# Loading routed experts by matrix (w1, w3, w2) instead of by row block, with a wait in front of each product

**Profile.** The page is one execution under the profiler, slowest core; times in us unless marked ns, Lnnn a source line. Parts: engine busy times, 40 slices in busy tenths (PEclk is TensorE's granted clock), DMA queues, the critical chain, the costliest instruction groups (busy, mean ns, idle before and its releaser), DMA issues.

```text
span 1219.9 us, 22494 instructions
## 1 busy us (share of the span) xinstructions
PE 1147.4 (94%) x6538; PEld 986.3 (81%) x6539; DVE 576.9 (47%) x1453; ACT 373.8 (31%) x940; POOL 392.9 (32%) x533
## 2 busy tenths in 40 slices
PE   8999999999999999975799999999889999999865
PEld 7868888888888888855688888888778888888754
DVE  0356666666666666679333333333223333333312
ACT  2234444444444444424221221221111221221201
POOL 1132322223333232323243343343233443343321
PEclk9999999999999999997899999999989999999978
DMA  9315555555555555549883333334943333333782
GB/s 339 138 62 199 188 194 192 195 183 181 181 181 181 194 196 195 189 171 347 253 244 60 69 60 61 69 61 90 354 90 66 69 58 62 69 60 60 218 246 27
DMA packets 51975, 184.59 MB, mean 151 GB/s; under 512 B 6900, under 2 KB 11508, under 8 KB 44150
## 3 DMA queue, kind: packets, MB, share of 16 engines
q1 hardware_dynamic: 36086, 147.13, 35.0%
q0 software_dynamic: 15872, 37.24, 16.7%
HBM read 102.52 MB, written 81.79 MB: 151 GB/s over the span
## 4 chain that ended last, share of the span: by engine, by line
PE 84%; DMA 8%; DVE 4%; issue 2%; SPq 1%; POOL 1%; ACT 0%; DVEq 0%; POOLq 0%; ACTq 0%
PE bank L1098 16%; PE bank L1099 15%; PE bank L1102 15%; PE bank L1116 11%; PE bank L1120 5%; DMA ring<-expert_parts 3%; PE bank L1108 3%; PE bank L1065 3%; DMA rows_out<-acc,s_idx 3%; PE bank L1262 2%; PE bank L1151 2%; PE bank L1121 2%; PE bank L1117 2%; PE bank L1196 2%; DMA h<-xn_rows,g_idx 2%; PE bank L1145 2%
## 5 line engine op out<-in xcount | busy, mean ns | idle before, releaser
L1098 PE MATMUL bank<-ring,xnT_hl 128*128 x560 | 213.2, 381 | 14.3 <-DMA ring<-expert_parts 11.9
L1099 PE MATMUL bank<-ring,xnT_hl 128*128 x560 | 205.2, 366 | 0.0
L539 POOL DMA_INDIRECT rows_out<-acc,s_idx x70 | 112.3, 1604 | 215.8 <-DVE acc L1005 215.8
L474 POOL TENSOR_TENSOR blk_hl<-cutting,blk_hl 128x1408 fp32r<-128x1408 f32 x32 | 103.0, 3218 | 208.5 <-ACT blk_hl L634 208.5
L692 ACT ACTIVATE hT_hl<-bank 128x512 fp32r<-128x512 f32 x70 | 42.0, 600 | 360.8 <-PE bank L1109 360.8
L1102 PE MATMUL bank<-ring,xnT_hl 128*128 x560 | 136.6, 366 | 0.0
L1014 DVE TENSOR_TENSOR hT_hl<-bank,hT_hl 128x512 fp32r<-128x512 f32 x70 | 48.4, 691 | 182.2 <-ACT hT_hl L692 182.2
L1098 PEld LDWEIGHTS bank<-ring,xnT_hl 128*128 128x128 f32 x560 | 106.8, 191 | 26.3 <-issue 17.4
L1116 PE MATMUL bank<-ring,hT_hl 128*128 x420 | 117.4, 416 | 2.1 <-issue 1.3
L1099 PEld LDWEIGHTS bank<-ring,xnT_hl 128*128 128x128 f32 x560 | 106.8, 191 | 8.6
L1102 PEld LDWEIGHTS bank<-ring,xnT_hl 128*128 128x128 f32 x560 | 106.3, 190 | 7.2
(11 more groups left out here) (242 smaller groups left out, 2182.9 us busy)
## 6 DMA issues: line engine op xcount, KB each, us to landing
expert_parts<-blk_hl SPq DMA_DIRECT2D x32, 1408.0 KB, 5.8
ring<-expert_parts SPq DMA_DIRECT2D x24, 1408.0 KB, 8.8
cutting<-in_wpack SPq DMA_DIRECT2D x32, 704.0 KB, 7.5
xn_rows<-xn SPq DMA_DIRECT2D x32, 256.0 KB, 5.2
rows_out<-acc SPq DMA_DIRECT2D x32, 256.0 KB, 4.3
ring<-expert_parts SPq DMA_DIRECT2D x8, 704.0 KB, 8.0
ring<-expert_parts SPq DMA_DIRECT2D x16, 224.0 KB, 8.6
fold<-in_WqT SPq DMA_DIRECT2D x3, 1024.0 KB, 8.9
```

What stands on the lines that cost most here:

```text
L474: nc.gpsimd.tensor_tensor(blk_hl[:, 1, :], blk_raw, part(blk_hl, 0), ALU.subtract).then_inc(c_lo, 1)
L539: pool.indirect_dma_start(out=out[:, :], out_offset=bass.IndirectOffsetOnAxis(ap=s_idx[:, 0:1], axis=0), in_=y_sb[:], in_offset=None, comp ...
L1098: MM(dst, x[0], w[0], start=start and n == 0, stop=False)
L1099: MM(dst, x[0], w[1], start=False, stop=False)
```

**Starting point.**

| | before |
|---|---|
| median of 3 runs | 1221.49 us (1217.22 to 1223.75) |
| profiled execution: its own time / span | 1221.6 us / 1219.9 us |
| mean granted TensorE clock | 0.972 |
| PE busy / PEld busy | 1147.4 us (94%) / 986.3 us (81%) |
| DVE / ACT / POOL busy | 576.9 / 373.8 / 392.9 us |
| `ring<-expert_parts`, whole row blocks | 24 of 1408 KB, 8.8 us each to landing |

**Reference program.**

```python
def _L0_ffn_ref(x, gate_w, w1, w2, w3, sw1, sw2, sw3, expert_bias):
    BS, SLEN, DIM, HID, E, TOPK = (4, 512, 512, 448, 8, 2)
    bs, slen, dim = x.shape
    T = bs * slen
    xf = x.reshape(T, dim)
    scores = jax.nn.softmax((xf @ gate_w).astype(jnp.float32), axis=-1)
    _, sel = jax.lax.top_k(scores + expert_bias[None, :], TOPK)
    top_scores = jnp.take_along_axis(scores, sel, axis=1)
    flat_sel = sel.reshape(-1)
    counts = jnp.bincount(flat_sel, length=E).astype(jnp.int32)
    order = jnp.argsort(flat_sel, stable=True)
    top_scores_sorted = top_scores.reshape(-1)[order]
    token_idx = order // TOPK
    routed_in = xf[token_idx] * top_scores_sorted[:, None]
    h = jax.nn.silu(jax.lax.ragged_dot(routed_in, w1, counts)) * jax.lax.ragged_dot(routed_in, w3, counts)
    routed_out = jax.lax.ragged_dot(h, w2, counts)
    out = jax.nn.silu(xf @ sw1) * (xf @ sw3) @ sw2
    out = out.at[token_idx].add(routed_out)
    return out.reshape(bs, slen, dim)
h = _L0_tok_ref(x, L0_tok_W, L0_tok_b)          # patches of 128 samples, stride 64, to 512 channels: 64 x 63 tokens
h = h + _L0_attn_ref(_layernorm(h, axis=-1), ...)   # 3 heads, each over all 512 channels
h = h + _L0_ffn_ref(_layernorm(h, axis=-1), ...)
```

**Patch.** Each matrix of an expert gets a semaphore of its own. SyncE loads w1 (four transfers, high and low part together), then w3 (four), then w2 (five), and between the transfers of one matrix it waits for nothing; before matrix m of expert e it waits for matrix m of expert e - 1. A row of a transfer is then two runs of 448 or 512 words, in place of one run of 2816. TensorE waits for w1 at the head of a tile, for w3 ahead of the products with w3, and for w2 ahead of the products with w2, where it reads the number of the previous tile's expert once more.

```diff
--- before.py
+++ after.py
@@ -38,7 +38,7 @@
 assert CHUNKS == TILES
 W_WORDS = KT * BLK
 RING_PLACES = 4
-EXPERT_DMAS = (2, 5)
+MATRIX_DMAS = (KT, KT, KT + 1)
 GW = HID + EXPERTS
 
 
@@ -240,7 +240,7 @@
         c_hi, c_lo = sem("c_hi"), sem("c_lo")
         w_hi, w_lo = sem("w_hi"), sem("w_lo")
         s_F, w_Fh, w_F = sem("s_F"), sem("w_Fh"), sem("w_F")
-        s_expert = [sem(f"s_expert{b}") for b in range(2)]
+        s_expert = [sem(f"s_expert_w{m}") for m in (1, 3, 2)]
         s_zrow, s_xnst, s_accst = sem("s_zrow"), sem("s_xnst"), sem("s_accst")
         s_gather, s_scatter = [sem(f"s_gather{c}") for c in range(2)], sem("s_scatter")
         s_issue = sem("s_issue")
@@ -358,27 +358,27 @@
             sp.wait_ge(s_cut, 16 * CHUNKS)
 
 
-            def load_expert(e):
-
+            def load_matrix(e, m):
+
+                if e > 0:
+                    sp.wait_ge(s_expert[m], 16 * MATRIX_DMAS[m] * e)
                 for k in range(KT):
-                    b = k % 2
-                    before = 16 * EXPERT_DMAS[b] * e + (16 if k >= 2 else 0)
-                    if before > 0:
-                        sp.wait_ge(s_expert[b], before)
                     o = (e % RING_PLACES) * PLACE + k * 2 * BLK
                     src = parts_dram[e * KT + k]
-
-                    def part_in(p0, p1, to, a, n):
-                        sp.dma_start(ring[p0:p1, o + to:o + to + n].bitcast(f32), src[p0:p1, a:a + n]).then_inc(
-                            s_expert[b], 16)
-                    if k < FULL:
-                        part_in(0, P, 0, 0, 2 * BLK)
+                    if m < 2 or k < FULL:
+                        a, n = m * HID, (HID, HID, DIM)[m]
+                        sp.dma_start(ring[:, o:o + 2 * BLK].bitcast(f32).rearrange("p (h w) -> p h w", h=2)[:, :, a:a + n],
+                                     src.rearrange("p (h w) -> p h w", h=2)[:, :, a:a + n]).then_inc(s_expert[m], 16)
                     else:
 
-                        part_in(0, REST, 0, 0, 2 * BLK)
-                        part_in(REST, P, 0, 0, 2 * HID)
-                        part_in(REST, P, 2 * HID, BLK + 2 * HID, DIM)
-                        part_in(REST, P, BLK, BLK, 2 * HID)
+                        to = o + 2 * HID
+                        for p0, p1, a in ((0, REST, 2 * HID), (REST, P, BLK + 2 * HID)):
+                            sp.dma_start(ring[p0:p1, to:to + DIM].bitcast(f32), src[p0:p1, a:a + DIM]).then_inc(
+                                s_expert[m], 16)
+
+            def load_expert(e):
+                for m in range(3):
+                    load_matrix(e, m)
 
             load_expert(0)
             load_expert(1)
@@ -1278,26 +1278,33 @@
                 transpose_channels(bank[3], ract).then_inc(R["e_htps"], 1)
 
             def down(j, place):
+                weights_in(2, expert_of(j))
                 pe.wait_ge(R["e_htsb"], j + 1)
                 pe.wait_ge(R["e_ysb"], j)
                 down_products(bank[4], rhT_hl, lambda k, m: weights(place, k, 2 * HID, DIM)[m],
                               lambda: pe.wait_ge(R["e_hlo"], j + 1)).then_inc(R["e_yps"], 1)
 
+            def expert_of(j):
+                return pe.value_load(tile_expert[0:1, bass.ds(j, 1)], min_val=0, max_val=EXPERTS - 1)
+
+            def weights_in(m, e):
+                pe.wait_ge(s_expert[m], 16 * MATRIX_DMAS[m] * (e + 1))
+
             def place_of(j):
                 return pe.value_load(tile_place[0:1, bass.ds(j, 1)], min_val=0, max_val=RING_PLACES - 1)
 
             def slot_tile(t, c, before=True, after=True):
                 j = 2 * t + c
-                e = pe.value_load(tile_expert[0:1, bass.ds(j, 1)], min_val=0, max_val=EXPERTS - 1)
+                e = expert_of(j)
                 place = place_of(j)
-                for b in range(2):
-                    pe.wait_ge(s_expert[b], 16 * EXPERT_DMAS[b] * (e + 1))
+                weights_in(0, e)
                 pe.wait_ge(R["e_xsb"], j + 1)
                 if before:
                     pe.wait_ge(R["e_act"], j)
                 up(j, place, 0, bank[1], R["e_h1ps"])
                 if before:
                     transpose_hidden(j - 1)
+                weights_in(1, e)
                 up(j, place, HID, bank[2], R["e_h3ps"])
                 if after:
                     transpose_rows(t + c, 1 - c)
```

**After the run.** Change in run time: -1.8%.

| | before | after |
|---|---|---|
| median | 1220.36 us (1217.22 to 1223.75, 4 runs) | 1199.80 us (1198.22 to 1201.52, 4 runs) |
| ratio after/before, 95% interval | | 0.982 (0.9801 to 0.9838) |
| profiled execution: its own time / span | 1221.6 / 1219.9 us | 1200.56 / 1198.7 us |
| mean granted TensorE clock | 0.972 | 0.982 |

The kernel became 20.6 us faster, 1.8%. The prediction had 1210 us and a range of 1203 to 1221 us: the direction was right, the gain came out almost twice as large, and the time lies outside the range. (The median before is now that of four runs; the fourth took 1219.23 us.)

A forecast was written before the change was run, and what follows sets the result against it. The prediction took TensorE to set the pace in the stage of the 70 slot tiles. Its last-burst terms, -11.5 - 2.2 + 1 + 1 = -11.7 us, led to 1210 us, with a range of 1203 to 1221 us.

The forecast's parts named there:

- The step that failed: Bursts before the last: change less, same bytes still compete with gathers; shorter runs and more transfers may shift 3 us either way.
- a sum that came out right by luck: Last burst, experts 6 and 7: -11.5 - 2.2 + 1 + 1 = -11.7 us, all on the path to the end.
- The first term: Last burst: TensorE's 11.54 us standstill until the whole of expert 7 lands goes away, -11.5 us.
- before TensorE is free: Last burst: w1 of expert 7 is in by about 1170 us, TensorE ends expert 6 at 1172.3 us.
- The clock term: Behind the gap ahead of expert 7: products at the lower clock, 4.64 against 2.42 us; without it -2.2 us.
- The two terms of 1 us: Last burst: TensorE waits about 1 us for w3; the last tile's gather, wanted earlier, takes back another 1 us.
- The way to end slower that did not happen: Each of 70 tiles: extra register load and wait open 0.25 us gaps, 17.5 us, 1227 us; slower by over 0.5%: chance 0.13.

The follow-up runs named there:

- the other one with long runs: The kernel before, its runs of 11264 bytes kept, without the wait that allows only two row blocks under way: 1223.88 us, ratio 1.0013.

**Why the prediction was right in its direction and wrong in its size.**

**The main cause.** The weights of the routed experts are loaded in three bursts of two experts each beside the slot tiles, whose rows GpSimd gathers and scatters by small DMAs. The change has two effects there of similar size, and the prediction had only the second in its sum. Loading by matrix cuts each row of a load from one run of 11264 bytes into runs of 1792 and 2048 bytes, and the small gathers and scatters of the slot tiles get through beside the loads: a gather into `h` in the second burst lands in 6.7 us in place of 10.7 us, and TensorE no longer stands still for its rows. The kernel before with its loads cut into such short runs, and the order by row block and the wait for the whole expert kept, took 1208.5 us, beside 1222.2 us for the kernel before on the same chip. Waiting by matrix lets TensorE start on the last expert before the rest of it has landed: with the wait for the whole expert put back into the changed kernel it took 1211.1 us, against 1199.8 us with the wait by matrix. In the spans of the profiled executions the 21.2 us are 12.8 us for the new loads (1219.9 to 1207.1 us) and 8.4 us for the new wait (1207.1 to 1198.7 us). The medians divide it about evenly: 0.9907 of the time before with the new loads alone, 0.982 with both.

**The step that failed.** The prediction said that the bursts of loads other than the last would change by at most 3 us either way, and put nothing for them in its sum, since the same bytes still compete with the gathers. The time up to the last burst fell by 9.3 us: 2.2 us up to the start of the second burst and 7.1 us from there to the third. The bytes were the same but for 2% (5376 in place of 5504 KB for an expert), and so was the rate, 301 against 297 GB/s in 45 us at the second burst (850 to 895 us in both kernels). But contention is not settled by bytes alone. TensorE's idle time there was 45 - 38.35 = 6.65 us, and most of it stood in the trace of before as waits of 1.59 and 4.50 us for gathered rows, with a granted clock of 0.92 over the stretch; after, the clock is 1.00 and TensorE has 2.02 us left idle. The prediction did not set side by side how long a gather into `h` took beside the loads (10.7 us) and away from them (3.5 us), and that pair was in the trace of before.

**What in the loads does it.** Putting more long row blocks under way at once did not help (1223.9 us; gathers into `h` in the second burst of 11.8 us). Cutting the runs with the order by row block kept did (1208.5 us, 7.0 us). Runs of half the length lie between (1214.7 us, 7.5 us), with the same bytes as before. Shorter runs also meant smaller and more transfers in these kernels (7 for an expert, 11 with half runs, 13 with short ones), and no run kept one and changed the other; what speaks for the run is what was moved while the 128 rows of one gather were. The loads had 135 packets in that time before, 160 with half runs and 155 after, so about one for each row; but one took 0.40, 0.19 and 0.08 us, and the 128 rows needed 4.6, 3.2 and 2.0 us. Over 16 DMA engines 128 rows are 8 each (an estimate, as the trace does not tell the engines apart), and 8 x (0.40 - 0.08) = 2.6 us is the whole difference of 4.6 and 2.0 us. The other 1.4 us of 10.7 - 6.7 = 4.0 us lie before the first and behind the last row, and their cause stays open. The Trainium skill, "DMA: Bandwidth & Descriptors", section "Queues, rings and completion order", says that each DMA engine takes turns between the queues that have work for it, packet by packet. The traces agree in that the two queues got about equal numbers of rows through, and in that a gather into `h` takes longer with longer runs (6.7, 7.5, 10.7 us) and changes little with how many transfers are queued (10.7 and 11.8 us); no run here shows how many rows went into one turn.

**What the short runs did not cost.** Loads in short runs might have been slower. They were not: 301 against 297 GB/s over the second burst, although the packets of the whole execution rose from 51975 to 71175. The "Specifications" table of the same page of the Trainium skill ("DMA: Bandwidth & Descriptors") puts the least transfer for full rate at 512 bytes; the runs here, 1792 bytes and more, agree with it.

**The last burst: a sum that came out right by luck.** The prediction had -11.5 us for the gap in which TensorE waited for expert 7, -2.2 us for the lower clock behind it, and +1 us each for a short wait for w3 and for the last gather: -11.7 us. Measured from the start of the burst to the end it was -11.9 us. The first term was about right, for a reason that shifted: counted from the start of the burst, the first product with expert 7 came after 30.8 us in place of 42.2 us, which is 11.4 us. Of these the wait by matrix gave 9.0 us; with the wait for the whole expert put back, the first product came after 39.9 us, so 2.4 us are the loads of expert 7 landing sooner, which the prediction did not have. And w1 had not landed "before TensorE is free". It came 2.4 us later than forecast, after 30.8 us where an even landing would have given 28.4 us (1170 - 1141.6); why, stays open. TensorE was free 5.3 us sooner in the burst, after 25.4 us in place of 30.7 us, as it no longer waited 2.59 us for a gather in it, with slower products behind that wait (2.69 us for six that otherwise take 1.65 to 1.67 us). So a wait of 5.44 us for w1 was left. The clock term was wrong: after a gap of 5.44 us TensorE ran just as slowly as after one of 11.54 us (granted clock 0.50 in both, and 4.64 us from the first product with w1 to the transposes, against 2.42 us at the full clock). The two terms of 1 us did not show: TensorE did not wait for w3 of expert 7, nor for the last tile's rows. That -2.2 and +2 us, all three missing, nearly cancel is luck.

**The way to end slower that did not happen.** One more register load and one more semaphore wait per tile might have opened a gap in each of the 70 tiles. From 640 to 840 us TensorE was busy for 200.00 of 200.00 us both before and after, so they opened no gap there.

**What the parts add up to.** In the spans of the profiled executions: 21.2 us = 2.2 us up to the second burst + 7.1 us to the third + 11.9 us to the end. Of the last part some 3 us belong to the short runs (78.3 us in the kernel before and 76.6 us in the other one with long runs, 75.2 us with short ones and the same wait) and 9 us to the wait by matrix (75.4 to 66.4 us). How the first 2.2 us divide stays open; 0.5 us of them had been gained before the first slot tile began (588.82 against 588.34 us for its transposes).

**What to carry to other kernels.**

When large loads run beside small, urgent transfers, compare the landing time of the small ones inside and outside a burst: for a gather it was 10.7 against 3.5 us here, and cutting the runs of the loads from 11264 bytes to about 2 KB brought it to 6.7 us at the same rate. Count a change in the shape of a transfer as a change of its own, even where bytes and order seem to be the subject. And when the last data to land set the end, split the wait by the order of use; the gain is at most the time between the landing of the first part and of the whole. Here it was 9.0 us of the last burst.

**What the runs showed of the hardware that was not expected.**

The run length of a load on one queue bears on how long a gather on another takes: for the gathers into `h` of the second burst 10.7 us at 11264 bytes, 7.5 us at 5632, 6.7 us at 1792 and 2048, while more long row blocks under way made nothing better (11.8 us without the limit). About as many load packets as gathered rows went by in each case (135, 160 and 155 for 128 rows), and the time of one load packet, 0.40, 0.19 or 0.08 us, went with the time that the rows took, 4.6, 3.2 or 2.0 us. A shorter gap did not spare TensorE the lower clock: after 5.44 us of idleness the granted clock was 0.50, as after 11.54 us.
